# A vision tower on eight cores: the steps of every engine in another order, and two unread products fewer

## The edit

The lists of all five engines (the queue of loads and stores among them) are put in another order. The functions, their operands, their semaphores and the banks stay as they are. `(unread, 0)` stands 20 times in both lists; `(unread, 1)` stands 25 times before and 23 times after. The diff is cut to the start and the end of the lists; the middle is interleaved anew in the same manner.

```diff
--- before.py
+++ after.py
@@ -408,15 +408,15 @@
-        (load, "tok"), (first_x, 0, 0), (first_x, 0, 1), (first_x, 0, 2), (load, "attn"), (load, "setup"),
-        (first_x, 1, 0), (write_v, 0), (next_x, 2), (read_v, 0, 0), (write_v, 1), (read_v, 0, 1),
...
+        (first_x, 0, 0), (load, "tok"), (first_x, 0, 1), (first_x, 0, 2), (load, "attn"), (load, "setup"),
+        (first_x, 1, 0), (write_v, 0), (next_x, 2), (read_v, 0, 0), (next_x, 3), (write_v, 1), (read_v, 0, 1),
...
@@ -989,69 +990,69 @@
         (unread, 0), (unread, 0), (unread, 0), (unread, 0), (unread, 0), (unread, 0), (unread, 0), (unread, 0),
-        (unread, 0), (unread, 0), (unread, 0), (unread, 0), (unread, 0), (tok_part, 0, 0, 2), (unread, 0),
-        (unread, 0), (unread, 0), (unread, 0), (unread, 0), (unread, 0), (tok_part, 0, 2, 4),
-        (tok_part, 0, 4, 6), (unread, 0), (h0_turn, 0), (unread, 0), (unread, 0), (unread, 0), (unread, 0),
...
+        (unread, 0), (unread, 0), (unread, 0), (unread, 0), (unread, 0), (unread, 0), (unread, 0), (unread, 0),
+        (unread, 0), (unread, 0), (tok_part, 0, 0, 2), (unread, 0), (tok_part, 0, 2, 4), (tok_part, 0, 4, 6),
+        (unread, 0), (h0_turn, 0), (unread, 0), (unread, 0), (unread, 0), (unread, 0), (unread, 0), (setup_a,),
...
-        (l2_in, 1, 1), (l1_qm, 2), (l2_out, 1), (l1_mt, 2), (unread, 1), (x3_sum, 2), (turn_l1, 3), (l3_w, 0),
-        (unread, 1), (l1_attn, 2), (unread, 1), (unread, 1), (unread, 1), (l1_k, 3), (x3_sum, 3), (unread, 1),
-        (unread, 1), (unread, 1), (unread, 1), (unread, 1), (unread, 1), (l3_wi, 0), (turn_l2, 2), (l1_kt, 3),
-        (unread, 1), (turn_l3, 1), (l3_in, 0, 0), (unread, 1), (l1_g, 3), (l2_in, 2, 0), (l2_in, 2, 1),
-        (l1_qm, 3), (base_sum, 2), (l2_half, 2, 0), (l1_mt, 3), (l2_half, 2, 1), (unread, 1), (l1_attn, 3),
-        (l3_in, 0, 1), (unread, 1), (l3_w, 1), (unread, 1), (l3_wi, 1), (l3_out, 0), (turn_l2, 3),
-        (l3_in, 1, 0), (unread, 1), (unread, 1), (turn_l3, 2), (l2_in, 3, 0), (l2_in, 3, 1), (base_sum, 3),
-        (unread, 1), (l2_half, 3, 0), (l2_half, 3, 1), (unread, 1), (unread, 1), (l3_w, 2), (l3_in, 1, 1),
-        (l3_in, 2, 0), (l3_in, 2, 1), (l3_wi, 2), (l3_out, 1), (turn_l3, 3), (bias_sum, 2), (unread, 1),
-        (l3_half, 2, 0), (l3_w, 3), (l3_in, 3, 0), (l3_half, 2, 1), (l3_wi, 3), (l3_in, 3, 1), (bias_sum, 3),
-        (l3_half, 3, 0), (unread, 1), (l3_half, 3, 1), (unread, 1), (unread, 1),
...
+        (l2_in, 1, 1), (l1_qm, 2), (l2_out, 1), (unread, 1), (l1_mt, 2), (l3_w, 0), (turn_l1, 3), (x3_sum, 2),
+        (unread, 1), (unread, 1), (l1_attn, 2), (unread, 1), (unread, 1), (l1_k, 3), (unread, 1), (unread, 1),
+        (unread, 1), (unread, 1), (l3_wi, 0), (x3_sum, 3), (unread, 1), (turn_l2, 2), (l1_kt, 3), (turn_l3, 1),
+        (unread, 1), (l1_g, 3), (l3_in, 0, 0), (l2_in, 2, 0), (l2_in, 2, 1), (base_sum, 2), (l1_qm, 3),
+        (l2_half, 2, 0), (l1_mt, 3), (l2_half, 2, 1), (unread, 1), (l3_in, 0, 1), (l1_attn, 3), (unread, 1),
+        (l3_w, 1), (unread, 1), (l3_out, 0), (unread, 1), (unread, 1), (unread, 1), (turn_l2, 3), (l3_wi, 1),
+        (unread, 1), (l3_in, 1, 0), (l2_in, 3, 0), (turn_l3, 2), (l2_in, 3, 1), (unread, 1), (base_sum, 3),
+        (l2_half, 3, 0), (l2_half, 3, 1), (unread, 1), (l3_w, 2), (l3_in, 1, 1), (l3_in, 2, 0), (l3_in, 2, 1),
+        (l3_wi, 2), (l3_out, 1), (bias_sum, 2), (turn_l3, 3), (l3_half, 2, 0), (l3_half, 2, 1), (l3_w, 3),
+        (l3_in, 3, 0), (unread, 1), (l3_wi, 3), (l3_in, 3, 1), (bias_sum, 3), (l3_half, 3, 0), (l3_half, 3, 1),
+        (unread, 1), (unread, 1),
...
@@ -1674,62 +1675,62 @@
-        (norm_stats, 3, "6"), (store_w_i, 2), (norm_apply, 3, "6"), (rank_tokens, 2), (lo_l3, 3), (add_b2, 1),
-        (store_w_i, 3), (select_tokens, 2), (rank_tokens, 3), (end_pair, 2), (select_tokens, 3), (end_pair, 3),
...
+        (store_w_i, 2), (select_tokens, 1), (norm_apply, 3, "6"), (rank_tokens, 2), (lo_l3, 3), (add_b2, 1),
+        (select_tokens, 2), (end_pair, 2), (store_w_i, 3), (rank_tokens, 3), (select_tokens, 3), (end_pair, 3),
```

More of the change, by code:

```diff
@@ L410, in _ @@
             for step, *at in (
-                    (load, "tok"), (first_x, 0, 0), (first_x, 0, 1), (first_x, 0, 2), (load, "attn"), (load, "setup"),
-                    (first_x, 1, 0), (write_v, 0), (next_x, 2), (read_v, 0, 0), (write_v, 1), (read_v, 0, 1),
[L413 to L419, removed]
+                    (first_x, 0, 0), (load, "tok"), (first_x, 0, 1), (first_x, 0, 2), (load, "attn"), (load, "setup"),
+                    (first_x, 1, 0), (write_v, 0), (next_x, 2), (read_v, 0, 0), (next_x, 3), (write_v, 1), (read_v, 0, 1),
+                    (write_ctx, 0, 0), (read_v, 1, 0), (load, "experts"), (write_v, 2), (write_ctx, 0, 1),
+                    (read_ctx, 0, 0), (write_ctx, 0, 2), (load, "late"), (write_ctx, 0, 3), (write_ctx, 1, 0),
+                    (read_ctx, 0, 1), (read_v, 1, 1), (write_ctx, 1, 1), (read_ctx, 1, 0), (read_v, 2, 0),
+                    (write_ctx, 1, 2), (write_ctx, 1, 3), (write_ctx, 2, 0), (read_v, 2, 1), (write_ctx, 2, 1),
+                    (read_ctx, 1, 1), (write_v, 3), (read_v, 3, 0), (read_ctx, 2, 0), (write_ctx, 2, 2), (write_ctx, 2, 3),
+                    (write_ctx, 3, 0), (read_v, 3, 1), (read_ctx, 2, 1), (write_ctx, 3, 1), (read_ctx, 3, 0),
+                    (write_ctx, 3, 2), (write_ctx, 3, 3), (write_comb, 0), (read_ctx, 3, 1), (spread_comb, 0),
                     (write_comb, 1), (spread_comb, 1), (write_comb, 2), (spread_comb, 2), (write_comb, 3),
@@ L529, in _ @@
[L529 to L533, removed]
@@ L534, in _ @@
-                    (finish_pair, 0), (rstd_pow, 3, "6"), (base_ffn, 2), (route, 1), (base_ffn, 3), (finish_pair, 1),
+                    (rstd_pow, 0, "a"), (rstd_pow, 1, "a"), (rstd_pow, 2, "a"), (split_w1, 0), (split_w1, 1),
+                    (split_w1, 2), (rstd_pow, 3, "a"), (split_w1, 3), (rstd_pow, 0, "m"), (norm_apply, 0, "m"),
+                    (rstd_pow, 1, "m"), (norm_apply, 1, "m"), (rstd_pow, 2, "m"), (sum_experts, 0, 1),
+                    (norm_apply, 2, "m"), (sum_experts, 0, 2), (rstd_3, 0), (rstd_4, 0), (base_attn, 0),
@@ new lines, in _ @@
+                    (rstd_pow, 3, "m"), (sum_experts, 1, 1), (sum_experts, 1, 2), (norm_apply, 3, "m"), (rstd_4, 1),
+                    (rstd_pow, 0, "5"), (sum_experts, 2, 1), (sum_experts, 2, 2), (base_mlp, 0), (rstd_3, 1), (rstd_4, 2),
+                    (rstd_3, 2), (base_attn, 1), (rstd_pow, 1, "5"), (rstd_pow, 0, "6"), (base_ffn, 0),
+                    (sum_experts, 3, 1), (base_mlp, 1), (base_attn, 2), (rstd_4, 3), (rstd_3, 3), (base_attn, 3),
+                    (rstd_pow, 2, "5"), (rstd_pow, 1, "6"), (base_ffn, 1), (base_mlp, 2), (rstd_pow, 3, "5"),
@@ L535, in _ @@
+                    (rstd_pow, 2, "6"), (route, 0), (base_mlp, 3), (rstd_pow, 3, "6"), (base_ffn, 2), (base_ffn, 3),
+                    (finish_pair, 0), (route, 1), (finish_pair, 1),
             ):
@@ new lines, in _ @@
+                    (unread, 0), (unread, 0), (tok_part, 0, 0, 2), (unread, 0), (tok_part, 0, 2, 4), (tok_part, 0, 4, 6),
+                    (unread, 0), (h0_turn, 0), (unread, 0), (unread, 0), (unread, 0), (unread, 0), (unread, 0), (setup_a,),
+                    (setup_biases,), (unread, 0), (unread, 0), (turn_a, 0), (unread, 0), (setup_wqk,), (g_mm, 0, 0),
+                    (v_mm, 0), (setup_kqv,), (g_mm, 0, 1), (tok_part, 1, 0, 2), (setup_u, 0), (scores, 0, 0),
+                    (scores, 0, 1), (setup_u, 1), (tok_part, 1, 2, 4), (tok_part, 1, 4, 6), (scores, 0, 2), (setup_u, 2),
@@ new lines, in _ @@
+                    (turn_probs, 0, 0, 0), (turn_probs, 0, 0, 1), (h0_turn, 1), (turn_probs, 0, 0, 2),
+                    (turn_probs, 0, 0, 3), (setup_u, 3), (scores, 0, 3), (scores, 0, 4), (weigh_v, 0, 0),
+                    (turn_probs, 0, 1, 0), (turn_probs, 0, 1, 1), (scores, 0, 5), (turn_a, 1), (turn_ctx, 0, 0),
+                    (turn_probs, 0, 1, 2), (turn_probs, 0, 1, 3), (v_mm, 1), (g_mm, 1, 0), (scores, 0, 6),
+                    (tok_part, 2, 0, 2), (tok_part, 2, 2, 4), (tok_part, 2, 4, 6), (weigh_v, 0, 1), (turn_probs, 0, 2, 0),
@@ new lines, in _ @@
+                    (turn_probs, 0, 2, 1), (g_mm, 1, 1), (scores, 0, 7), (turn_probs, 0, 2, 2), (scores, 1, 0),
+                    (turn_ctx, 0, 1), (turn_probs, 0, 2, 3), (h0_turn, 2), (turn_probs, 0, 3, 0), (scores, 1, 1),
+                    (turn_probs, 0, 3, 1), (turn_probs, 0, 3, 2), (weigh_v, 0, 2), (turn_probs, 0, 3, 3),
+                    (turn_probs, 1, 0, 0), (turn_ctx, 0, 2), (turn_probs, 1, 0, 1), (scores, 1, 2), (scores, 1, 3),
+                    (turn_a, 2), (turn_probs, 1, 0, 2), (turn_probs, 1, 0, 3), (v_mm, 2), (weigh_v, 0, 3),
@@ new lines, in _ @@
+                    (tok_part, 3, 0, 2), (tok_part, 3, 2, 4), (tok_part, 3, 4, 6), (scores, 1, 4), (scores, 1, 5),
```

(142 more changed lines are left out.)

144 lines of the change are left out of this document (removed).

## What the kernel has to compute

```python
h = tok(x)                                   # patches of 16x16 times W, 196 tokens of 64 channels
h = h + attn0(layernorm(h))                  # 8 heads, softmax over 196 tokens
h = h + experts(layernorm(h))                # 8 experts, 64 -> 256 -> 64, the best 2 of each token
h = h + attn1(layernorm(h))                  # linear attention, then an MLP with exact gelu
h = h + ffn(h)                               # router: the best 97 of 196 tokens go through an MLP

def ffn(x):
    weights = x @ wr + br
    sel = top_k(weights, 98)[:97]
    y = (gelu(x[sel] @ w1 + b1) @ w2 + b2) * weights[sel]
    return zeros.at[sel].set(y) + x
```

## Baseline

| | before |
|---|---|
| median of 3 runs | 240.11 us (240.1 to 240.94) |
| the profiled execution: its time | 240.62 us |
| its span (slowest core; 237.5 to 238.8 us over the cores) | 238.8 us |
| TensorE busy | 232.6 us, 97% |
| VectorE busy | 168.1 us, 70% |
| ScalarE busy | 151.3 us, 63% |
| GpSimd busy | 66.9 us, 28% |
| mean granted TensorE clock | 0.999 of full speed |
| the chain that ended last | TensorE 90%, DMA 5%, VectorE 3% |

### Its profile

How to read it: one execution, slowest core, us unless ns; L and a number is a source line. 1 busy time by engine, 2 the same in 40 slices (tenths; PEclk the granted TensorE clock), 3 DMA queues, 4 the chain that set the end, 5 groups by cost and what they waited for, 6 DMA issues and landing times.

```text
span 238.8 us, 5292 instructions; the slowest of 8 cores (237.5 to 238.8 us)
## 1 busy us (share of the span) xinstructions
PE 232.6 (97%) x1846; PEld 174.0 (73%) x1846; DVE 168.1 (70%) x581; ACT 151.3 (63%) x462; POOL 66.9 (28%) x96
## 2 busy tenths in 40 slices
PE   7999999999999999999999989999999999999995
PEld 7886766667676666666757668669769759888994
DVE  0043797596779878986894645959876888897755
ACT  2003787777769875897455566576758854683950
POOL 6010010010010000299030042392284273534440
PEclk9999999999999999999999999999999999999999
DMA  6952600857711611413144727015024000000001
GB/s 132 306 200 53 174 5 21 220 152 230 213 46 38 160 46 42 118 50 101 45 127 111 142 61 137 0 8 133 1 40 101 0 0 3 1 3 0 17 4 50
DMA packets 12954, 19.65 MB, mean 82 GB/s; under 512 B 2488, under 2 KB 10336, under 8 KB 12416
## 3 DMA queue, kind: packets, MB, share of 16 engines
q1 hardware_dynamic: 12928, 19.31, 31.5%
HBM read 15.25 MB, written 4.06 MB: 81 GB/s over the span
## 4 chain that ended last, share of the span: by engine, by line
PE 90%; DMA 5%; DVE 3%; issue 1%; ACT 1%; SPq 0%; DVEq 0%; ACTq 0%
PE bank L545 70%; PE bank L687 10%; PE bank L635 3%; DMA x_px<-comb_scratch 3%; PE bank L711 3%; DMA comb_scratch<-comb_t 2%; PE bank L941 1%; PE bank L820 1%; PE bank L767 0%; DVE x_px L1555 0%; PE bank L627 0%; DVE x3b L1265 0%; DVE x L1265 0%; PE bank L840 0%; DVE ctx_sb L1265 0%
## 5 line engine op out<-in xcount | busy, mean ns | idle before, releaser
L1076 ACT ACTIVATE prob<-bank,nmax 98x196 f32<-98x196 f32 x128 | 52.8, 432 | 9.9 <-DVE nmax L1391 8.3
L1391 DVE TENSOR_REDUCE nmax<-bank 98x2 f32<-98x392 f32 x64 | 33.7, 555 | 8.1 <-PE bank L545 8.0
L687 PE MATMUL bank<-pack_tok,prob 98*98 98x98 f32 x256 | 28.9, 252 | 0.2
L545 PE MATMUL bank<-x_a,g_sb 64*98 64x196 f32 x256 | 28.0, 343 | 0.1
L687 PEld LDWEIGHTS bank<-pack_tok,prob 98*98 98x98 f32 x256 | 22.2, 127 | 7.9 <-issue 5.6
L1076 ACT ACTIVATION_READ_ACCUMULATOR prob<-bank,nmax 98x1 f32 x128 | 27.4, 214 | 0.0
L545 PEld LDWEIGHTS bank<-x_a,g_sb 64*98 64x98 f32 x256 | 19.1, 161 | 9.2 <-issue 8.3
L545 PE MATMUL bank<-prob_t,v_tok 98*64 98x392 f32 x128 | 24.4, 500 | 0.3 <-DVE ctx_sb L1265 0.2
L545 PE MATMUL bank<-x_in,w_hi 128*128 128x392 f32 x64 | 24.4, 382 | 0.1
L1130 ACT ACTIVATE hid<-bank,pack_late 128x392 f32<-128x392 f32 x32 | 17.0, 583 | 8.4 <-PE bank L545 8.3
L545 PE MATMUL bank<-x_in,w_lo 128*128 128x392 f32 x64 | 21.7, 340 | 0.0
(11 more groups left out here) (212 smaller groups left out, 495.6 us busy)
## 6 DMA issues: line engine op xcount, KB each, us to landing
x_px<-in_x_dram SPq DMA_DIRECT2D x3, 1176.0 KB, 8.3
ctx_scratch<-ctx_sb SPq DMA_DIRECT2D x16, 196.0 KB
ctx_r<-ctx_scratch SPq DMA_DIRECT2D x8, 392.0 KB, 3.8
...
```

Of the source, the lines that this page charges most:

```text
L545: return nc.tensor.matmul(o, l, r, start=start, stop=stop)
L687: last = nc.tensor.transpose(bank[PT_BANK[t % 2]][0:CH, q * CH:(q + 1) * CH], p[:, 4 * hh + q, tc * CH:(tc + 1) * CH], ident[0:CH, 0:CH])
L1076: last = nc.scalar.activation(prob[c][0:CH, n * TOK:(n + 1) * TOK], bank[b][0:CH, i * TOK:(i + 1) * TOK], ACT.Exp, bias=nmax[c][:, n:n + 1 ...
L1391: V.tensor_reduce(nmax[c][:, n:n + 3:2], bank[slot_banks("q", j, s // 2)[k % 2]][0:CH, 0:PAIR].rearrange("p (n t) -> p n t", n=2), AX_X, A ...
```

## On the chip

New time over old: 1.0147, so slower.

The new kernel takes 244.19 us (243.61 to 244.54, 4 runs) against 240.21 us before. The medians are 4.0 us apart; the ratio, taken round by round, is 1.0147 with a 95% interval of 1.0122 to 1.0173, or 3.5 us (2.9 to 4.2 us). Some executions of these kernels take 262 to 275 us at a lower granted clock; they are left out of every median and ratio here.

The account below looks back on a forecast made before the run. The prediction took TensorE to bound the kernel: 240.1 us less 0.7 us for two unread products, with a few tenths of new waits against a few tenths saved, was given as 239.5 us, range 238.2 to 241.3.

Parts of the forecast that it names:

- TensorE bounds the kernel, and the clock is full.: Whole kernel: TensorE busy 232.6 of 238.8 us, only 3.0 us of waits, granted clock at full speed throughout.
- Leaving out two late unread products (TensorE products whose result nobody reads) brings 0.7 us.: Late part: unread products take 0.35 us each on TensorE, so two fewer move both ends 0.7 us earlier.
- The early unread products and the start cost nothing.: Start: all twenty early unread products still precede the first transpose of h, so the start should end where it did.
- VectorE finishes pair 2 ahead of the last weights, and the last pair waits for TensorE's product alone.: End: operations of 0.35 and 0.42 us leave VectorE's last chain; the last pair then waits only for TensorE's product.
- A few tenths of new waits against a few tenths saved.: Other moves: they only add or remove waits, 3.0 us at most to remove; a few tenths each way.
- The strongest way to the other side: TensorE, in denser order, meets unready VectorE and ScalarE results, several times 0.4 to 0.9 us: 241.5 us; slower by over 0.5%: 0.19.

## Looking back

### Why the prediction was wrong

**What cost the time.** The new order puts VectorE's operations on two SBUF operands beside GpSimd operations that read SBUF, and there they are held until GpSimd is nearly done: a multiply took 1.30 us instead of 0.29, a scaling of a norm 1.12 instead of 0.43, a selection 0.71 instead of 0.16, two ranking operations 0.88 instead of 0.42 each. VectorE's busy time rose from 168.1 to 172.4 us for the same 581 instructions (mean of the cores; the five named make 3.2 of the 4.7 us of the profiled one). TensorE, which had only 0.4 us of listed waits behind 142 us before, then stood for what came behind the held operations, 0.89 and 0.94 us at the two worst places. With GpSimd's additions and multiplications replaced by fills of about the same length that read nothing, the new order took 240.75 us instead of 244.19, and the old one 240.10 instead of 240.21: by the ratios 3.0 of the 3.5 us are this. With all arithmetic kept, one VectorE step and eight GpSimd steps moved back brought the new order to 242.21 us, which by the ratios takes half of the loss away.

Step by step:

- *TensorE bounds the kernel, and the clock is full.* Right, before and after: it is busy 232.5 and 232.9 us, and the granted clock is 0.999 to 1.000 on all cores of both profiles.
- *Leaving out two late unread products (TensorE products whose result nobody reads) brings 0.7 us.* Not seen. Their records are gone, 46 instead of 50 in the tail, and yet TensorE is busy 0.4 us longer. With the fills in place of GpSimd's sums it is busy 232.0 us in the new order and 232.2 us in the old one, so about 0.2 us shows there. The saving was not timed by itself. (The sum also rounds: 240.1 less 0.7 is 239.4, and 239.5 us was given.)
- *The early unread products and the start cost nothing.* Right. The first transpose of h starts at 13.10 us (13.30 before), and with the old lists up to 126 us and the new ones behind them the kernel takes 244.2 us, no less than the new one. Both lists hold 28 early unread products; the description of the kernel before and that of the change give 20. Of the 28, 20 stand ahead of that transpose in both lists, and on these the step rests.
- *VectorE finishes pair 2 ahead of the last weights, and the last pair waits for TensorE's product alone.* Right: behind the last transpose of router weights, which releases the last ranking, the span needed 6.0 us before (232.78 to 238.8) and needs 5.4 us now (237.10 to 242.5), and ahead of the last sum VectorE waits 0.49 us for TensorE's product.
- *A few tenths of new waits against a few tenths saved.* This step failed. TensorE's waits grew by 2.9 us in the mean of the cores (2.6 to 5.5 us) and its busy time by 0.4 us, together 3.3 us, where the mean span rose by 3.1 us (238.2 to 241.3). The busy time fell by 0.9 us (232.9 to 232.0) when the holds were taken away, so about that much of it was stalls too short to be listed as waits. The step took VectorE's durations from the rows of before as fixed, and looked only at how many waits there were to remove. How much slack stood behind each of VectorE's results could not be read from the waits: a wait of zero says nothing of by how much it is zero. The second thing it missed is that an operation's length depends on what runs beside it.
- *The strongest way to the other side: unread products had filled waits, and in the denser order TensorE meets results that are not ready, several times 0.4 to 0.9 us, 241.5 us.* The symptom came as described, with the waits of 0.89 and 0.94 us. The size was 2.7 us short, since most of it came not from lateness by order but from longer operations.

The rest, 0.5 us (240.75 against 240.21 us), is the price of the order itself, and whatever the two unread products should have saved comes on top; its largest sign is two waits of 0.4 and 0.2 us for a normalised operand in the last stage. Why they arise is open. TensorE's wait for the first weighing of the experts, whose operand comes by DMA, is longer on the slowest core (1.3 us against 0.9), but five of the eight cores waited there before and only two wait now, so it does not account for the loss. By stages, the new lists behind 200 us alone cost 1.4 us, so by difference about 2.1 us fall to the expert stage.
